# The end of a graph-convolution and expert kernel: another order for the last quads, and the last quad in two halves

**Profile.** How to read it: one execution, slowest core, us unless ns; L and a number is a source line. 1 busy time by engine, 2 the same in 40 slices (tenths; PEclk the granted TensorE clock), 3 DMA queues, 4 the chain that set the end, 5 groups by cost and what they waited for, 6 DMA issues and landing times.

```text
span 576.2 us, 13083 instructions
## 1 busy us (share of the span) xinstructions
PE 465.9 (81%) x3793; PEld 448.6 (78%) x3793; DVE 432.9 (75%) x1819; ACT 327.0 (57%) x902; POOL 358.7 (62%) x354
## 2 busy tenths in 40 slices
PE   2768999999998898988868889999998889888000
PEld 2668989999898888888757878999998888788000
DVE  4575796989898897877585785445479899889775
ACT  3133446453645436664445556677788888888433
POOL 2374645464544468777776377767777777377770
PEclk9797999999999989798987999999999999999555
DMA  7798887888789783666826245666856777586641
GB/s 197 251 315 265 285 257 268 267 279 262 274 260 307 219 301 131 233 201 199 240 98 207 79 143 161 179 180 168 228 157 182 219 212 210 158 225 174 176 127 42
DMA packets 127572, 120.04 MB, mean 208 GB/s; under 512 B 8432, under 2 KB 111120, under 8 KB 127376
## 3 DMA queue, kind: packets, MB, share of 16 engines
q1 hardware_dynamic: 117568, 101.73, 56.8%
q0 software_dynamic: 8192, 16.79, 10.3%
q10 hardware_dynamic: 1744, 0.69, 0.7%
HBM read 69.37 MB, written 41.94 MB: 193 GB/s over the span
## 4 chain that ended last, share of the span: by engine, by line
PE 34%; DVE 28%; issue 12%; DMA 10%; ACT 9%; POOL 4%; SPq 1%; DVEq 1%; POOLq 0%; ACTq 0%
PE AG L712 11%; DMA adj_st<-in_adj 7%; PE AG L538 6%; PE AG L731 6%; POOL gath L480 4%; DVE vv L1112 4%; DVE st L1055 3%; PE TR L697 3%; PE GP L731 2%; ACT xn L797 2%; DVE sm L1103 2%; PE TR L731 2%; DVE mm_ L1128 2%; ACT hid L980 2%; DVE ysb L1407 2%
## 5 line engine op out<-in xcount | busy, mean ns | idle before, releaser
L470 POOL DMA_INDIRECT expert_inputs<-xhat,pos x128 | 125.8, 983 | 53.1 <-issue 38.6
L480 POOL DMA_INDIRECT gath<-expert_outputs,pos x128 | 126.0, 984 | 49.3 <-issue 47.3
L712 PE MATMUL AG<-w2b,hid 128*128 x768 | 122.5, 283 | 10.8 <-DVE ysb L1407 7.3
L712 PEld LDWEIGHTS AG<-w2b,hid 128*128 128x128 f32 x768 | 102.3, 194 | 15.6 <-issue 15.0
L538 PE MATMUL AG<-zp,mask_even 128*128 128x258 f32 (+1 forms) x512 | 80.7, 302 | 10.1 <-DVE vv L1112 6.1
L980 ACT ACTIVATE hid<-AG,wc 128x128 f32<-128x128 f32 x224 | 70.2, 369 | 30.8 <-PE AG L731 30.7
L1407 DVE TENSOR_TENSOR ysb<-AG,w2b 128x128 f32<-128x128 f32 x192 | 54.6, 284 | 42.1 <-PE AG L712 40.9
L538 PE MATMUL AG<-zp,mask_odd 128*128 128x258 f32 (+1 forms) x512 | 80.5, 302 | 5.9 <-DVE vv L1112 3.7
L731 PE MATMUL AG<-xsT,wc 128*128 128x128 f32 x448 | 71.4, 283 | 15.2 <-ACT hid L980 9.9
L835 ACT ACTIVATE ee<-vv,neg 128x256 f32<-128x256 f32 x64 | 32.6, 509 | 81.0 <-DVE vv L1112 80.1
L538 PEld LDWEIGHTS AG<-zp,mask_even 128*128 128x128 f32 x512 | 68.5, 199 | 12.3 <-issue 11.0
(11 more groups left out here) (153 smaller groups left out, 945.9 us busy)
## 6 DMA issues: line engine op xcount, KB each, us to landing
adj_st<-in_adj SPq DMA_DIRECT2D x32, 1024.0 KB, 7.2
expert_inputs<-zero SPq DMA_DIRECT2D x48, 256.0 KB, 8.0
xs<-expert_inputs SPq DMA_DIRECT2D x48, 256.0 KB
expert_outputs<-ysb SPq DMA_DIRECT2D x48, 256.0 KB
xhat<-in_x SPq DMA_DIRECT2D x8, 512.0 KB, 8.2
residual<-x1b SPq DMA_DIRECT2D x8, 512.0 KB, 4.5
xhat<-xn SPq DMA_DIRECT2D x8, 512.0 KB
out<-h SPq DMA_DIRECT2D x16, 256.0 KB, 4.0
```

What stands on the lines that cost most here:

```text
L470: pool.indirect_dma_start(xs_d[g][:, :], bass.IndirectOffsetOnAxis(ap=pos[:, b, k, t:t + 1], axis=0), xhat2[:, b * T + t, :], None).then_i ...
L480: pool.indirect_dma_start(gath[c % 4][:, t * KSEL + k, :], None, y_d[g][:, :], bass.IndirectOffsetOnAxis(ap=pos[:, n // T, k, n % T:n % T ...
L712: m = nc.tensor.matmul(YB[r % 2][:, 0:H], hid[:, r % 4, half, :], w2b2[:, bass.ds(e, 1), half * H:(half + 1) * H] .rearrange("p o c -> p ( ...
```

**Starting point.**

| | before |
|---|---|
| median of 3 runs | 580.97 us (577.82 to 582.04) |
| the profiled execution, its own time | 577.94 us |
| its span, first to last instruction | 576.2 us |
| mean granted TensorE clock | 0.926 |
| busy: TensorE | 465.9 us (81%) |
| busy: VectorE | 432.9 us (75%) |
| busy: GpSimd | 358.7 us (62%) |
| busy: ScalarE | 327.0 us (57%) |

**Task.**

```python
# x (8, 1024, 128), adj (8, 1024, 1024); E = 16 experts, K = 2
x = x + _L0_gnn_ref(_layernorm(x), ..., adj, adj)      # two graph convolutions
x = x + _L0_ffn_ref(_layernorm(x), ...)
# _L0_ffn_ref, the part that matters here:
topk_vals, topk_idx = jax.lax.top_k(x @ gate_w + gate_b, K)
topk_w = jax.nn.softmax(topk_vals, axis=-1)
h = jax.nn.relu(jnp.einsum('bsh,ehf->bsef', x, w1) + b1)
expert_out = jnp.einsum('bsef,efh->bseh', h, w2) + b2
sel = jnp.take_along_axis(expert_out, topk_idx[:, :, :, None], axis=2)
y = x + jnp.sum(topk_w[..., None] * sel, axis=2)
return (y - mu) / jnp.sqrt(var + EPS) * gamma + beta   # mu, var over the 128 features of y
```

**Change tried.** ScalarE now multiplies quad c + 2 by its gates right behind the normalisation of quad c, ahead of its work for quad c + 1. VectorE adds the outputs of quad c + 1 between the Newton steps of quad c and its gamma product; the statistics of quad c + 1 follow the residual addition of quad c. The last quad, 15, gets no gating on ScalarE: VectorE does it with fused multiply-adds, for two halves of two tiles one after the other, each with its own statistics, normalisation, output and store. The two halves have a semaphore each for their gathers.

```diff
# SyncE
-            for c in range(CT - 2, CQ):
+            for c in range(CT - 2, CQ - 1):
                 out_store(c, c % 2)
                 if c + 2 < CQ:
                     x1_load(c + 2)
+            for h in range(2):
+                sp.wait_ge(dve_out, CQ + h)
+                sp.dma_start(out_v[:, NT - QT + 2 * h:NT - QT + 2 * h + 2, :], oc[:, 1, 2 * h:2 * h + 2, :])\
+                    .then_inc(o_out[1], 16)
# GpSimd, gather_quad
-                        ).then_inc(gathered[c % 4], 16)
+                        ).then_inc(gathered[c % 4] if c < CQ - 1 else gathered_last[t // 2], 16)
# ScalarE
-            for c in range(CT - 1, CQ):
-                if c >= CT:
-                    gated(c, range(QT * KSEL))
+            for c in range(CT - 1, CQ - 1):
+                if c == CT - 1:
+                    gated(c + 1, range(QT * KSEL))
                 combine_rstd(c)
                 combine_norm(c, range(QT))
+                if CT <= c + 2 < CQ - 1:
+                    gated(c + 2, range(QT * KSEL))
+            for h in range(2):
+                n, q = CQ + h, slice(2 * h, 2 * h + 2)
+                rsqrt(mvc[:, q, 1], dve_varc, n, lnc[:, q], rc0[:, q], act_lnc, act_rsc)
+                act.wait_ge(dve_rstdc, n)
+                for t in (2 * h, 2 * h + 1):
+                    m = nc.scalar.activation(yc[1][:, t, :], yc[1][:, t, :], ACT.Identity, scale=rc0[:, t:t + 1],
+                                             bias=nmc[:, t:t + 1])
+                m.then_inc(act_nc, 1)
# VectorE
-            combine_rstd(CT - 1)
-            add_beta(CT - 1)
-            times_gamma(CT - 1)
-            add_residual(CT - 1)
-            for c in range(CT, CQ):
-                add_outputs(c)
-                combine_stats(c)
-                combine_var(c)
+            for c in range(CT - 1, CQ - 1):
                 add_beta(c)
                 combine_rstd(c)
+                if c < CQ - 2:
+                    add_outputs(c + 1)
                 times_gamma(c)
                 add_residual(c)
+                if c < CQ - 2:
+                    combine_stats(c + 1)
+                    combine_var(c + 1)
+            add_beta(CQ - 1)
+            y, u = yc[1], uc[1]
+            gl = gath[3].rearrange("p (t k) d -> p t k d", k=KSEL)
+            for h in range(2):
+                q, tiles = slice(2 * h, 2 * h + 2), (2 * h, 2 * h + 1)
+                dve.wait_ge(gathered_last[h], 32 * KSEL)
+                for k in range(KSEL):
+                    for t in tiles:
+                        n = NT - QT + t
+                        link(V.scalar_tensor_tensor(y[:, t, :], gl[:, t, k, :], gates[:, n, k:k + 1],
+                                                    y[:, t, :] if k else xhat2[:, n, :], ALU.mult, ALU.add))
+                    me.wait()
+                for t in tiles:
+                    link(V.bn_stats(stc[:, t, :], y[:, t, :]))
+                settled()
+                for t in tiles:
+                    m = V.bn_aggr(mvc[:, t, :], stc[:, t, :])
...
+                m.then_inc(dve_varc, 1)
+                dve.wait_ge(dve_varc, CQ + h)
+                newton(rc0[:, q], rc1[:, q], mvc[:, q, 1], act_rsc, CQ + h)
+                V.scalar_tensor_tensor(nmc[:, q], mvc[:, q, 0], -1.0, rc0[:, q], ALU.mult, ALU.mult)\
+                    .then_inc(dve_rstdc, 1)
+                dve.wait_ge(act_nc, CQ + h)
+                link(V.tensor_tensor(y[:, q, :], y[:, q, :], gamma[:].unsqueeze(1).broadcast_to([P, 2, H]), ALU.mult))
+                me.wait()
...
+                V.tensor_tensor(oc[:, 1, q, :], y[:, q, :], u[:, q, :], ALU.add).then_inc(dve_out, 1)
```

More of the change, by code:

```diff
@@ L225, in gnn_moe_kernel @@
         act_gated = sem("act_gated")
+        gathered_last = [sem(f"gathered_last{h}") for h in range(2)]
         def wait(eng, s, v):
@@ L418, in _ @@
                     x1_load(c + 2)
+            for h in range(2):
+                sp.wait_ge(dve_out, CQ + h)
+                sp.dma_start(out_v[:, NT - QT + 2 * h:NT - QT + 2 * h + 2, :], oc[:, 1, 2 * h:2 * h + 2, :])\
+                    .then_inc(o_out[1], 16)
             for u in range(2):
-                sp.wait_ge(o_out[u], 16 * CQ // 2)
+                sp.wait_ge(o_out[u], 16 * CQ // 2 + 16 * u)
                 sp.wait_ge(y_out[u], 16 * O0[NG])
@@ L1521, in _ @@
                 add_residual(c)
+                if c < CQ - 2:
[18 more added lines that the diff above has]
+                    m = V.bn_aggr(mvc[:, t, :], stc[:, t, :])
+                    if t == 2 * h:
+                        link(m)
+                m.then_inc(dve_varc, 1)
[6 more added lines that the diff above has]
+                me.wait()
+                if h == 0:
+                    dve.wait_ge(o_out[1], 16 * (CQ // 2 - 1))
+                V.tensor_tensor(oc[:, 1, q, :], y[:, q, :], u[:, q, :], ALU.add).then_inc(dve_out, 1)
```

**Predicted.** GpSimd's gather issues were taken to set the pace behind the last slot. Two halves of 5.3 us from 566.7 end near 577.3 instead of 573.32, less 0.2 for the store: net +3.8, 584.8 us, range 581.0 to 587.5.

**Effect.** The edit cost 0.64% of the run time.

| | before | with the change |
|---|---|---|
| median of 20 runs | 578.83 us (575.08 to 582.04) | 583.37 us (577.26 to 587.35) |
| ratio, 95% interval | | 1.0064 [1.0037, 1.0090] |
| the profiled execution, its own time | 577.94 us | 577.26 us |
| its span | 576.2 us | 575.5 us |

The kernel became 0.64% slower, 3.7 us of 578.83, with an interval of 2.1 to 5.2 us. (The ratio leaves out four runs of the changed kernel that lie over 1.5% above its fastest; the medians of all runs are 4.5 us apart.)

A forecast was written before the change was run, and what follows sets the result against it.

The forecast's parts named there:

- VectorE isn't free when the last rows land: Behind the last slot: VectorE still busy with quad 14 until about 566.0 us, then quad 15's beta addition until 566.7.
- ScalarE's gating of quad 14 holds quad 13's root: Gating quad 14 to 554.8 us, ahead of quad 13's 1.63 us root and Newton steps; quad 14's sums from about 556.4.
- Each half 5.3 us: Quad 15's halves, one behind the other: each has multiply-adds, statistics, root and Newton steps, half of 1.65 and of 1.4 us.
- The smaller store gives back 0.2 us: At the span's end, behind the last addition: the smaller store may give back 0.2 us.
- Gating off the path, 1.29 us: Quad 15, behind its last landing: the change takes 1.29 us of gating off the path to the end.
- GpSimd's gathers set the pace before: Behind the last slot: last gather issued at 561.18 us, landing 2.64 later, then quad 15 runs alone to 573.32.
- The way to no loss: Quad 14 not held by gating, first half done before the last landing: span 572.0 us, 4.2 less, time 576.8.

**Why the prediction was right, and where its steps were off.**

By the traces, the main cause of the 3.7 us is the cutting of the last quad into two halves that run one behind the other when the whole quad is there already, by an estimate for 1.9 to 2.8 us. Each part pays 2.6 us whatever its size, 1.6 of it for the root and the Newton steps (4.08 us for a part of one tile, 5.54 for two, 8.50 for four). In one piece, gated by VectorE, the quad took 8.50 us, in two halves 11.16, in four parts 16.40 (1.6% over the kernel of before); with the same instructions interleaved the four parts took 10.74 us and the kernel gained back 5.9 of its 9.2 us. Cutting in two adds 2.2 us: 2.7 up to the last addition less 0.5, since the store of 128 KB ends 2.37 us behind it and that of 256 KB 2.88.

The rest of the 4.0 us that the trace of the change is longer behind the last gather issue is the new order of quads 12 to 14, which alone lengthened that stretch by 0.9 us, and the gating and the beta addition on VectorE, another 0.9 (16.84 us to the end with the quad whole and gated by VectorE, 15.95 with it gated by ScalarE). Each share is the difference of two kernels, so they add up by construction. How the rest is split depends on where the count starts: from the end of the last matmul to the span's end the change costs 4.6 us and the quad whole and gated by VectorE 2.2, so that the cutting is 2.3; the new order alone costs 3.1 there, more than with VectorE's gating on top, so single traces don't settle shares of about 1 us.

Point by point:

- The time: 584.8 us was forecast from 580.97, 3.8 more; measured were 3.7 more (2.1 to 5.2). That the two lie so close is partly luck: the steps below miss by up to 0.9 us, in both directions.
- VectorE isn't free when the last rows land: right. Quad 14's residual ended 4.95 us behind the last gather issue, the first half began at 561.97, some 2.8 us behind the last landing, and the second half's rows waited for VectorE until 567.51.
- ScalarE's gating of quad 14 holds quad 13's root: right in kind, mis-sized in its parts. Quad 14's last gather took 3.58 us to land, not the 2.64 taken over from quad 15, so that the sums began 6.4 us behind that gather's issue instead of 5.6. Quad 14 itself took 9.3 us from sums to residual (forecast 9.6), and the beta addition 0.6 (forecast 0.7). The errors partly cancelled.
- Each half 5.3 us: too small, and its named parts add up to 5.2. The two took 5.54 and 5.62, 0.6 more together. The four multiply-adds come in two dependent pairs of 0.61 with a wait behind each, and the halved product and addition take 0.43 and 0.42, not half of 0.69. Cut in two, an operation of 0.69 us thus costs some 0.15 us more. The Trainium skill's "VectorE: DVE Perf Modes", section "The TRN2 errata — SBUF-src ops pay a fixed extra latency per instruction", gives an fp32 `tensor_tensor` addition N + 151 cycles at 0.96 GHz, 691 ns for 512 columns; by this formula 256 and 128 columns take 424 and 291 ns, an estimate. The traces show 0.69, 0.42 and 0.29 us and agree.
- The smaller store gives back 0.2 us: mis-sized, it gave 0.5 (2.88 to 2.37).
- Gating off the path, 1.29 us: the step that failed most, though the sum of the time has no term for it. Before, VectorE was busy with quad 14 until 564.90 while ScalarE gated quad 15 until 565.13, and waited only 0.25 us for it. What could be gained was 0.25, and VectorE then did the gating itself.
- GpSimd's gathers set the pace before: only by a hair. VectorE was done with quad 14 just 0.25 us before quad 15 was gated. With the old order and two halves the last gather was issued 28.1 us behind the end of the last matmul, before 26.8, and the end didn't follow it: VectorE ended quad 14 only 2.5 us behind that issue, before 3.7.
- The way to no loss, that quad 14 isn't held and the first half is done before the last landing: with the old order quad 14 wasn't held, but the first half still began at 561.96, 3.0 us behind the last issue at 558.97, and had nothing left to hide behind. For the first half, 5.54 us, to be done by the last landing (2.64 us behind the issue, an estimate), VectorE would have had to be free some 5.9 us sooner.

By timings alone, shares of 1 to 2 us are not told apart; they rest on the traces, one execution each. The quad kept whole and gated by VectorE timed no faster than the change (4.0 us over before, 2.1 to 5.8), although its trace ends 2.2 us sooner behind the last gather issue; the new order alone timed 2.5 us over before (0.9 to 4.1) and the old order with two halves 1.7 (-0.1 to 3.6). So it is not shown by timings that cutting in two costs more than the new order. That parts which run one behind the other cost time is shown by the two timed kernels of four parts; its size for two halves rests on the traces.

**What to carry to other kernels.**

Cutting the last piece of work in two helps only if the first half can run while the second is still on its way; ask first when the engine comes free and when the last data land. Where both halves are there already, each cut adds the chain's fixed steps (here 2.6 us of small operations and hand-overs between two engines) unless the halves are interleaved so that one fills the other's waits. And in a queue that runs in order, work that waits for late data (gating quad 14) should not stand ahead of work that is ready (quad 13's root): VectorE waited 3.93 us for that root here, though what this alone costs the kernel was not measured apart from the rest of the new order.

**What the runs showed that was not expected.**

The same code ahead of the last slot ended at very different times: the last matmul at 529.08, 530.65, 530.88, 531.31, 531.47, 533.40, 534.35 and 536.76 us in the eight traces, and the runs of one kernel spread over up to 10 us (572.10 to 581.22 for the kernel before in 35 runs). A change of 1 us in the tail is invisible in single spans, and a stretch has to be measured from an event within the same trace.

The time from a gather's issue to its landing wasn't constant either: 2.64 us for quad 15's last gather before and 3.58 for quad 14's last one with the change. A store of 256 KB and a load of the residual had been issued beside the latter, at 545.43 and 545.85 us; in the other five traces with the new order it took 3.42 to 3.94 us where that store was issued 0.37 us ahead of the gather, and 3.16 and 3.23 where it was issued 1.1 us ahead. That fits store and load as the reason, but no run moved them alone.
